# v projected behind q and k, denominators inverted by GpSimd, and new orders for filling and draining a decoder's batch loop

### What does this kernel compute?

```python
# attention: 16 heads of 16
q, k, v = x @ Wq.T, x @ Wk.T, x @ Wv.T          # x: layernorm of the input
q, k = rope(q), rope(k)
q, k = elu(q) + 1, elu(k) + 1
# for each t: K_sum += k_t ; KV += k_t v_t^T
# y_t = (q_t . KV) / max(q_t . K_sum, 1e-6)
x = x + Y @ Wo.T
# context: h = rmsnorm(layernorm(x)) @ W_in.T + b_in
#          patches = rmsnorm(ctx), decayed cumulative sum over patches,
#          row plug[t] of it (last patch that has ended at t) is added
x = x + h + depool[plug]
# experts: softmax router, each of 8 experts takes its top 224 of 1792 tokens,
# gelu(x @ W1 + b1) @ W2 + b2, scaled by the router's probability, added to x
```

### Which lines change?

- TensorE: the projection of v stands right behind that of q and k, and the two flips (of x1 and x2) ahead of the scores. ScalarE copies v to vp ahead of the copies of the flips.
- The denominators' maximum and inverse go from VectorE to GpSimd, which takes a power of -1 over 16 columns. VectorE divides q later, after the hit comparison.
- One instruction instead of two for the turned half of the rotation, and two instead of four for the mask; the layout of sm changes with it. The four score banks are one PSUM tensor.
- The rms factor of the context goes from GpSimd's product into the scale of ScalarE's copy of dep.
- Filling (slots up to 0) and draining (slots 14 to 17) have orders of their own on TensorE and VectorE; in slot -2 TensorE runs 14 and 18 matmuls whose result nobody reads.

The new order on TensorE, the functions that it calls being the pieces of the old slot:

```diff
+            def slot(k, j):
+                filling = isinstance(k, int) and k <= 0
+                draining = isinstance(k, int) and k >= B - 2
+                if isinstance(k, int) and k == -2:
+                    keep_array(14)
+                turn_qk(k, j)
+                if not filling:
+                    key_sum(k, j)
+                turn_x(k, j)
+                if has(k - 1) and not (draining and k == B):
+                    output_proj(k - 1, j + 1)
+                decay_rows(k, j)
+                patch_marks(k, j)
+                project_qk(k, j)
+                if filling:
+                    key_sum(k, j)
+                if draining:
+                    scores(k, j)
...
+            def slot(k, j):
+                filling = isinstance(k, int) and k <= 0
+                draining = isinstance(k, int) and k >= B - 2
+                if isinstance(k, int) and k == -2:
+                    keep_array(14)
+                turn_qk(k, j)
+                if not filling:
+                    key_sum(k, j)
+                turn_x(k, j)
+                if has(k - 1) and not (draining and k == B):
+                    output_proj(k - 1, j + 1)
+                decay_rows(k, j)
+                patch_marks(k, j)
+                project_qk(k, j)
+                if filling:
+                    key_sum(k, j)
+                if draining:
+                    scores(k, j)
+                    turn_x2(k, j)
+                    values(k, j, 0)
+                    turn_x1(k, j)
+                    router(k, j)
+                    values(k, j, 1)
+                    if k == B - 1:
+                        output_proj(B - 1, j)
+                    context_in(k, j)
+                    context_rows(k, j)
+                    return
+                project_v(k, j)
+                turn_x1(k, j)
+                turn_x2(k, j)
+                scores(k, j)
+                if isinstance(k, int) and k == -2:
+                    keep_array(18)
+                context_in(k, j)
+                router(k, j)
+                values(k, j, 0)
+                values(k, j, 1)
+                context_rows(k, j)
 
             slots(pe, slot)
```

The rest, cut to its core:

```diff
-        sc = [pb(f"sc{i}", [128, 512]) for i in range(4)]
+        sc_all = pb("sc_all", [128, 4 * 512])
+        sc = [sc_all[:, i * 512:(i + 1) * 512] for i in range(4)]
         tpb
...
-        mask = causal.rearrange("s (c e t) -> s c e t", c=1, e=1).to_broadcast([T, 2, 2, T])
-
-        def raw(q):
-            return sc[q][0:T, 0:4 * T].rearrange("s (c e t) -> s c e t", c=2, e=2)
-
-        def masked(j, q):
-            return sm[:, j % 2].rearrange("s (c q e) t -> s c q e t", c=2, q=4)[:, :, q]
+        mask = causal.rearrange("s (q h t) -> s q h t", q=1, h=1).to_broadcast([T, 2, 4, T])
+
+        def raw(half):
+            return sc_all[0:T, half * 1024:(half + 1) * 1024].rearrange("s (q n) -> s q n", q=2)[:, :, 0:4 * T].rearrange("s q (h t) -> s q h t", t=T)
+
+        def masked(j, half):
+            return sm[:, j % 2, 2 * half:2 * half + 2]
...
-                if n != 1:
+                if n != 1 and not (n == 2 and isinstance(b, int) and b == B - 1):
                     pool.wait_ge(rstd_ready[n], b + 1)
                     pool.sem_inc(pool_passed, 1)
                     pool.tensor_scalar(shifted[:, n, j:j + 1], mv[:, n, j, 0:1], rstd[:, n, j:j + 1], -1.0, ALU.mult, ALU.mult).then_inc(shifted_ready[n], 1)
...
-                if has(k - 2):
+                if has(k - 2) and not (isinstance(k, int) and k == B):
                     norm_power(2, k - 2, (j + 2) % STEP, EPS_LN)
                 if has(k - 1):
 
                     norm_power(1, k - 1, (j + 3) % STEP, EPS_LN * EPS_RMS / (1 + EPS_RMS))
+                if isinstance(k, int) and k == B:
+                    norm_power(2, k - 2, (j + 2) % STEP, EPS_LN)
+                if has(k + 1):
+                    pool.wait_ge(den_ready, k + 2)
+                    pool.sem_inc(pool_passed, 1)
+                    pool.tensor_scalar(den1[:], den[:], EPS_DEN, None, ALU.max).then_inc(den1_ready, 1)
+                    pool.wait_ge(den1_ready, k + 2)
+                    pool.tensor_tensor(rden[:], den1[:], const("minus_one")[0:T].to_broadcast([T, H]), ALU.pow).then_inc(rden_ready, 1)
...
-                    pool.wait_ge(cxr_ready, k + 1)
-                    pool.sem_inc(pool_passed, 1)
-                    pool.tensor_scalar(hp[0:T, j, :], cx[:, j, 0:D], cxr[:, j:j + 1], None, ALU.mult).then_inc(cxn_ready, 1)
-                    pool.wait_ge(cxn_ready, k + 1)
-                    pool.tensor_tensor(hp[0:T, j, :], hp[0:T, j, :], ginit[:], ALU.mult).then_inc(hp_ready, 1)
+                    pool.tensor_tensor(hp[0:T, j, :], cx[:, j, 0:D], ginit[:], ALU.mult).then_inc(hp_ready, 1)
...
+                    act.wait_ge(cxr_ready, k)
+                    act.activation(dep[0:T, (j + 1) % 2, :], tp[1][0:T, 0:T], ACT.Copy, scale=cxr[:, (j + 3) % STEP:(j + 3) % STEP + 1]).then_inc(dep_ready, 1)
...
+            def keep_array(n):
+
+                pe.wait_ge(consts_ready, 1)
+                for _ in range(n):
+                    pe.matmul(sc[3][:, 0:128], ones_b[:], ones_b[:], start=True, stop=True)
...
-                    dve.tensor_tensor(turned[:, :, 0, :], halves[:, :, 1, :], sin(0), ALU.mult)
-                    dve.tensor_tensor(turned[:, :, 1, :], halves[:, :, 0, :], sin(1), ALU.mult).then_inc(rope_done, 1)
-                if isinstance(k, int) and k == -1:
-                    patch_ends()
-                    dve.wait_ge(ld_tab2, 16)
-                    dve.wait_ge(place_ready, 1)
-                    hits_of(k + 1, (j + 1) % STEP)
+                    dve.tensor_tensor(turned, halves[:, :, ::-1, :], sin, ALU.mult).then_inc(rope_done, 1)
...
+            def filling(k, j):
+                stats_x(k, j)
+                if k == SLOT0:
+                    constants_to_bf16()
+                    normalise(0, k + 3, (j + 3) % STEP, xn[:, 0, (j + 3) % STEP, :])
+                if k == SLOT0 + 1:
+                    carry_bytes()
+                rotate(k, j)
+                if k == SLOT0 + 1:
+                    patch_ends()
+                if k == -1:
+                    dve.wait_ge(ld_tab2, 16)
+                    dve.wait_ge(place_ready, 1)
+                if has(k + 1):
+                    key_product(k, j)
+                    denominator(k, j)
+                    divide_q(k, j)
+                    hits_of(k + 1, (j + 1) % STEP)
+                mask_scores(k, j, (0, 1))
+                if k == 0:
+                    fold_gains()
+                count_ends(k, j)
+                exponent_map(k, j)
+                plugs(k, j)
+
+            def slot(k, j):
+                if isinstance(k, int) and k <= 0:
+                    filling(k, j)
+                    return
+                draining = isinstance(k, int) and k >= B - 2
+                if not (draining and k == B):
+                    add_x2(k, j)
+                key_product(k, j)
+                if not (draining and k == B):
+                    aggr_x2(k, j)
+                denominator(k, j)
+                if has(k - 1):
+                    add_x1(k - 1, j + 3)
+                if has(k - 1):
+                    stats_x1(k - 1, j + 3)
+                if has(k - 1):
+                    bn_aggr(1, k - 1, (j + 3) % STEP)
+                if draining and k == B:
+                    add_x2(k, j)
+                    aggr_x2(k, j)
+                stats_x(k, j)
+                if draining:
+                    mask_scores(k, j, (0,))
+                norm_x1(k, j)
+                if draining and k == B + 1:
+                    dve.wait_ge(st_rows[(B - 1) % STEP], 16 * (B // STEP))
+                    normalise(2, B - 1, (B - 1) % STEP, xr[:, (B - 1) % STEP, 0:D])
+                if isinstance(k, int) and k == B:
+                    tables_to_bf16()
+                if has(k + 1):
+                    hits_of(k + 1, (j + 1) % STEP)
+                divide_q(k, j)
+                rotate(k, j)
+                mask_scores(k, j, (1,) if draining else (0, 1))
+                logits(k, j)
+                count_ends(k, j)
+                exponent_map(k, j)
+                plugs(k, j)
+                softmax_scale(k, j)
...
```

More of the change, by code:

```diff
@@ L73, in constants @@
         "minus_half": np.full((128, 1), -0.5),
+        "minus_one": np.full((128, 1), -1.0),
         "t_plus_1": (t + 1)[:, None],
@@ L208, in decoder_layer @@
         kT = sb("kT", [128, 2, 2, T])
-        sm = sb("sm", [T, 2, H, T])
+        sm = sb("sm", [T, 2, 4, 4, T])
         qk = sb("qk", [T, D])
@@ L510, in slot @@
                     act.wait_ge(dep_full, k)
-                    act.activation(dep[0:T, (j + 1) % 2, :], tp[1][0:T, 0:T], ACT.Copy).then_inc(dep_ready, 1)
+                    act.wait_ge(cxr_ready, k)
```

(159 more changed lines are left out.)

### What did one profiled run look like?

How to read it: one execution, slowest core, us unless ns; L and a number is a source line. 1 busy time by engine, 2 the same in 40 slices (tenths; PEclk the granted TensorE clock), 3 DMA queues, 4 the chain that set the end, 5 groups by cost and what they waited for, 6 DMA issues and landing times.

```text
span 345.9 us, 7220 instructions
## 1 busy us (share of the span) xinstructions
PE 278.0 (80%) x2287; PEld 215.6 (62%) x2287; DVE 260.2 (75%) x734; ACT 199.3 (58%) x526; POOL 167.5 (48%) x246
## 2 busy tenths in 40 slices
PE   1567999999999999999977521137999999999992
PEld 1233667666767666667665311013599999999992
DVE  1567889999999999899876527776367887788761
ACT  2223557666676666676644236550297779777960
POOL 4222667766666766666554210001427545745243
PEclk9878999999999999999999655555899999999998
DMA  7999000111210021121011010000147879877422
GB/s 229 267 304 360 30 13 18 41 54 55 54 53 19 35 53 56 54 56 41 14 38 31 17 42 0 1 0 4 52 149 174 258 195 263 202 235 213 100 27 27
DMA packets 23447, 33.17 MB, mean 96 GB/s; under 512 B 2440, under 2 KB 18572, under 8 KB 23308
## 3 DMA queue, kind: packets, MB, share of 16 engines
q1 hardware_dynamic: 20572, 29.08, 27.7%
q0 software_dynamic: 2848, 3.75, 6.2%
HBM read 27.26 MB, written 5.56 MB: 95 GB/s over the span
## 4 chain that ended last, share of the span: by engine, by line
PE 71%; DVE 15%; ACT 4%; issue 4%; DMA 2%; POOL 2%; POOLq 1%; SPq 0%; DVEq 0%; ACTq 0%
PE mm L686 9%; PE mm L738 6%; PE mm L722 5%; PE tp L618 5%; PE mm L820 4%; PE mm L822 4%; PE mm L821 4%; PE sc L806 4%; PE sc L808 4%; PE sc L807 4%; PE sc L697 4%; PE mm L715 3%; PE sc L666 3%; DVE hits L1051 3%; PE mm L744 3%
## 5 line engine op out<-in xcount | busy, mean ns | idle before, releaser
L483 POOL DMA_INDIRECT out<-yo,idx x16 | 33.2, 2077 | 41.0 <-DVE yo L1142 38.9
L469 POOL DMA_INDIRECT xg<-rows,idx x16 | 19.8, 1238 | 47.0 <-DVE idx L1113 39.0
L423 POOL TENSOR_SCALAR spread<-mv 112x1 f32<-112x1 f32 x48 | 14.4, 299 | 54.7 <-DVE mv L914 53.1
L820 PE MATMUL mm<-w_hi,h_hi 128*112 128x256 f32 x128 | 36.6, 286 | 0.1
L686 PE MATMUL mm<-wqkv,xnT 128*112 128x512 f32 x64 | 35.6, 684 | 0.4 <-ACT xnT L508 0.4
L822 PE MATMUL mm<-w_hi,h_lo 128*112 128x256 f32 x128 | 35.8, 279 | 0.0
L821 PE MATMUL mm<-w_lo,h_hi 128*112 128x256 f32 x128 | 35.7, 279 | 0.0
L806 PE MATMUL sc<-x_hi,w_hi 128*128 128x224 f32 x128 | 35.1, 275 | 0.5 <-DVE x_lo L1121 0.5
L1005 DVE TENSOR_TENSOR sm<-sc,tab 112x448 f32<-112x448 f32 x64 | 35.3, 612 | 0.0
L808 PE MATMUL sc<-x_hi,w_lo 128*128 128x224 f32 x128 | 35.1, 274 | 0.0
L807 PE MATMUL sc<-x_lo,w_hi 128*128 128x224 f32 x128 | 35.1, 274 | 0.0
(11 more groups left out here) (190 smaller groups left out, 802.1 us busy)
## 6 DMA issues: line engine op xcount, KB each, us to landing
w1s<-w SPq DMA_DIRECT2D x8, 1024.0 KB, 6.6
w2s<-w SPq DMA_DIRECT2D x8, 1024.0 KB
cx<-ctx_patches SPq DMA_DIRECT2D x16, 224.0 KB, 2.8
rows<-xr SPq DMA_DIRECT2D x16, 115.5 KB, 1.9
out<-xs SPq DMA_DIRECT2D x16, 112.0 KB, 2.4
xs<-x SPq DMA_DIRECT2D x3, 448.0 KB, 8.2
b2r<-b SPq DMA_DIRECT2D x1, 896.0 KB, 11.7
wqkv<-wqkvT SPq DMA_DIRECT2D x1, 768.0 KB, 4.6
```

Of the source, the lines that this page charges most:

```text
L483: pool.indirect_dma_start(out_rows, bass.IndirectOffsetOnAxis(ap=idx[:, h, e:e + 1], axis=0), yo[:, e % EU, h, :], None, compute_op=ALU.ad ...
L820: pe.matmul(got, h_hi[:, c, t], w2_hi[:, s, c, :], start=(c == 0), stop=False)
```

### How fast was the old version?

| | |
|---|---|
| time, median of 3 (lowest to highest) | 351.25 us (348.89 to 352.1) |
| the profiled execution, its own time | 347.68 us |
| its span | 345.9 us |
| busy share: TensorE, VectorE, ScalarE, GpSimd | 80%, 75%, 58%, 48% |
| one slot of the steady loop (projection of q and k at 101.56 and again at 111.86) | 10.30 us |
| 100 to 120 us, busy: TensorE, VectorE, ScalarE, GpSimd | 18.93, 18.66, 12.88, 13.41 us |
| in that loop slot, on the chain: projection of q and k; scores; the two flips; copy of v waited for | 1.77; 0.96; 0.57; 0.5 us |
| granted TensorE clock (share of full): 0 to 18, 18 to 36, 36 to 175 us | 0.92, 0.79, 1.00 |
| granted TensorE clock: 175 to 210, 210 to 346 us | 0.75, 0.86 |
| slot 1 of the pipeline begins at about | 37.4 us |
| last slot's router has its result, ranking begins at about | 205.5 us |

### What happened to the run time?

The edit cost 25.3% of the run time.

The changed kernel takes 438.03 us (median of 10 runs, 436.39 to 440.12), against 349.05 us for the kernel before beside it: the ratio is 1.253, with a 95% interval of 1.247 to 1.258. It is a quarter slower.

A forecast was written before the change was run, and what follows sets the result against it. The prediction saw TensorE (some 9.7 us) and VectorE (about 9.6) near the limit of a 10.30 us slot, VectorE becoming the limit. It summed 351.25 - 4 (loop) - 4 (filling) - 6 (draining) to about 337.5 us, range 329 to 346.

The forecast's parts named there:

- a gain of 14 us: Whole kernel: loop about 4 us, filling about 4 and draining about 6 faster, from 351.25 to about 337.5 us.
- I expect 16 columns to stay near 1 to 1.5 us, hidden mostly behind the hit comparison: Loop, GpSimd's power for q's division: 16 columns 1 to 1.5 us, one 0.57, mostly hidden behind VectorE's hit comparison.
- the sum: Whole kernel: 351.25 - 4 (loop) - 4 (filling) - 6 (draining), about 337.5 us.
- the rival: Loop: each power column costs 0.34 us, VectorE waits some 4 us more a slot; near 395 us; slower by over 1%: 0.08.
- The prediction's slower side: Loop: inversion over 5 us, VectorE waits some 4 us more in 14 slots; near 395 us; slower by over 1%: 0.08.
- The loop's gain of 0.2 to 0.4 us a slot: Some 14 slots: v projected earlier covers its copy, VectorE loses work but waits for GpSimd; about 4 us gained.
- Filling: Start: key sums behind the projection, places moved into the wait for GpSimd and ScalarE, dummy matmuls ahead; about 4 us gained.
- Draining: End: values leave the chain in two slots, last output projection and normalisation start earlier, last flip's lead shortens; about 6 us.

### Why was the prediction wrong?

The forecast was a gain of 14 us, and the kernel became 89 us slower. The main cause is GpSimd's power of -1 over 16 columns. With the maximum and the inverse put back on VectorE, and every other part of the change kept, the kernel took 348.34 us against 348.21 before, ratio 1.000 (0.996 to 1.004); with them moved to GpSimd alone, in the old order, it took 469.47.

**The step that failed: "I expect 16 columns to stay near 1 to 1.5 us, hidden mostly behind the hit comparison".** That was the price put on GpSimd's power, and VectorE's comparison of hits was to cover most of it. It took 3.04 us. One column took a median of 0.64 in the same place, so 15 more columns cost 2.40, or 0.16 us each, where the forecast allowed 0.03 to 0.06. Nor was it hidden: in a slot of the loop VectorE stood idle for 2.83 us of its 3.08. The profile before had the warning, a power of one column at 0.57 us where an add of one column took 0.23; I read the difference as mostly fixed. On VectorE the same 16 columns are a reciprocal of 0.23 us. The Trainium skill, GPSIMD Engine Reference, section 3.1, measures about 2.6 cycles per element for a tensor_tensor add on GpSimd; by that, at the 1.2 GHz it uses there, 15 more columns of an add would be an estimate of 0.03 us. The power's 2.40 us are some 70 times that: here an add's price could not stand in for a power's.

**What it does to a slot.** VectorE runs its program in order: division, rotation, masks. It waited 48.4 us over 16 slots for the power. TensorE then waited 3.25 us for the masks, and its clock, 1.00 throughout the loop before, had a mean of 0.81. The steps between the kernels that were run, each against the one above it:

| kernel | us | step |
|---|---|---|
| before | 348.2 | |
| all changed, inverse on VectorE | 348.3 | orders, v, merged instructions: 0.1 |
| power and maximum on GpSimd, power one column wide | 366.9 | hand-over: 18.5 |
| 16 columns, clock kept by unread matmuls | 409.5 | width: 42.6 (16 x 2.4 us of power is 38.4) |
| the change | 438.0 | lost clock: 28.5 |

The steps hold in this sequence only: in the old order the same power and maximum cost 121 us (469.5 - 348.2), since there VectorE divides q ahead of normalising x1. And the width still holds some lost clock, as the unread matmuls begin only in slot 2: with them the first output projection came at 48.1 us, with the narrow power at 43.7.

**The clock was left out of the sum, and of the rival too.** The prediction's slower side, which it held unlikely, had the right mechanism: columns that each cost time, and VectorE waiting for them. It gave that 0.34 us a column and 4 us a slot, and ended at 395 us. The columns cost half of that, and the time was still 43 us higher: 28.5 us are the clock, as a wait of TensorE was priced as its length only; about 11 are the gains elsewhere that it counted and that did not come (the forecast's 337.5 against 348.3); and the waits themselves came to 61 us (18.5 and 42.6) against 56 (14 slots of 4). Counted from 393.5, to which its terms add up, these three make the difference. With 36 unread matmuls in TensorE's gap the granted clock rose from 0.81 to 0.98 and 28.5 us came back, with the power and VectorE's wait unchanged. The Trainium skill, TensorE: Matmul & The Clock Gate, Part 1, says that the throttled state is the default and "activity releases the throttle"; this run, with its rise from 0.81 to 0.98, agrees.

**The hand-over counted as free.** The narrow power still cost 18.5 us. In that kernel VectorE waited 10.1 us for it over 15 slots. The rest lies on GpSimd: the two instructions stand in its program ahead of the norm of x and the rotation's sum, whose results ScalarE and VectorE need within the same slot. On the chain of waits they take 1.29 us (103.29 to 104.58), and a slot there took about 11.1 us (the sum of x1 starts at 100.76 and again at 111.82) against 10.45. Not all of it is the loop: the first output projection came at 43.7 us, against 37.7 with the inverse on VectorE. This is read from the traces; no run moved the two instructions inside GpSimd's program.

**The loop's gain of 0.2 to 0.4 us a slot did not come either.** It was to come from projecting v earlier, so that TensorE no longer waits for its copy, and from less work on VectorE. The copy of v did leave TensorE's chain. But with the inverse on VectorE the slot was 10.45 us, and 10.30 before: the chain passed to another ring, from VectorE's statistics through GpSimd's norms and rotation sum, ScalarE's two maps and VectorE's phi. The prediction named TensorE and VectorE as limits by their busy time and left GpSimd's and ScalarE's own work, 13 of 20 us each, out of the sum; a ring of dependences over four engines does not show in busy shares. This is read from the chain of waits and was not tested by shortening the ring.

**Filling: forecast 4 us, got 0.8** (first output projection at 38.5 before, 37.7 with the inverse on VectorE). It was to come from the key sums behind the projection, the patch places moved into a wait, and unread matmuls ahead. The work did come earlier: the projection of q and k in slot 0 started at 25.01 us on the chain of waits, where it had started at 29.77. Nearly all of that lead was lost again behind it, in slot 0. First the chain with the inverse on VectorE, then the one before:

```profile
25.01 3.52 PE mm L707 x4
...
29.84 0.34 DVE qk L1020
...
31.97 0.42 DVE hit L964
32.39 1.01 DVE sm L1088
...
33.54 2.62 PE mm L773 x32
```

```profile
29.77 3.06 PE mm L686 x4
...
33.88 0.33 DVE rot_b L996
34.20 1.07 DVE sm L1005 x2
```

The larger part is the new order. With the key sums moved behind the projection on TensorE, VectorE does the key product, the denominators, the division and the hits between the rotation and the masks, 2.55 us (29.84 to 32.39); before, it had done the denominators and the division while TensorE projected, and the masks followed the rotation at once. The rest is slower matmuls: the projection took 3.52 us where it had taken 3.06, the 32 matmuls of the first values 2.62 where they took 1.93, and the granted clock from 18 to 36 us was 0.69 where it was 0.79. The unread matmuls stand in slot -2, ahead of all this; the clock from 0 to 18 us was 0.97 with them, 0.92 before. Whether they cost the clock that was missing later was not tested.

**Draining: forecast 6 us shorter, was 1.5 longer.** The values were to leave the chain of waits, and the last output projection and normalisation to start earlier. The values stayed on it: in the new order it goes, in slot 14, through the scores, both masks and the second half of the values, and in slot 15 through the scores, one mask and both halves. In slot 16 the flip of x2 waits for a norm. From the kernel with the inverse on VectorE (start, us, piece):

```profile
175.11 1.08 PE sc_all L720 x16
176.19 1.07 DVE sm L1088
...
178.33 1.01 DVE sm L1088
...
179.39 0.96 PE mm L773 x16
180.35 1.05 PE mm L753 x4
...
190.32 0.44 DVE xs L1046
...
193.68 1.62 POOL rstd L427
...
197.61 0.91 PE sc_all L760 x4
198.53 1.88 PE mm L753 x4
...
201.30 0.44 DVE xs L1008
```

Putting x1 ahead of x2 in slot 16 made x2 of the batch before late, and the context projection (L753) stands behind that x2's router on TensorE, so the last context projection waits for it. From the last sum of x1 to the last sum of x2 it took 11.0 us (190.32 to 201.30), where it had taken 7.8 (190.53 to 198.29); 1.0 of that is a norm's power that took 1.62 us in place of 0.57. The part that the forecast had right is small: from there to the flip of the router's probabilities it took 6.6 us in place of 7.2. This is read from the chain, and no run put back one order alone.

### What carries over to other kernels?

Price a GpSimd function by an instruction of the same function and the same number of columns: where a power of one column costs 0.34 us more than an add of one, treat that difference as possibly per column before moving a wider one off VectorE, above all when VectorE did it in 0.23 us. Where TensorE runs at the full clock with hardly a gap, a new wait of 3 us costs more than 3 us; here the clock was 28.5 of 89 us. And before counting what a removed wait gives, follow the chain that comes next through all engines, not their busy shares.

### What did the hardware show beside that?

A power of one column on GpSimd takes about 0.6 us, but in slot 16 it took 1.61. Timelines of the changed kernel there, GpSimd first and then VectorE:

```profile
280.57 0.45 POOL L425 TENSOR_SCALAR spread<-mv 112x1 f32<-112x1 f32 x1 [0.42 <-DVE mv L998]
281.10 1.61 POOL L427 TENSOR_TENSOR rstd<-spread,tab 112x1 f32<-112x1 f32 x1
```

```profile
281.20 0.27 DVE L987 CAST own_h<-tab 128x224 f16<-128x224 f32 x1
281.38 0.16 DVE L988 CAST pick_h<-tab 128x8 f16<-128x8 f32 x1
281.46 1.22 DVE L989 CAST digits_b<-tab 112x2048 bf16<-112x2048 f32 x1
```

GpSimd's power ends at 282.71, just when VectorE's cast of 2048 columns ends (282.68). The same happens in the kernel with the inverse on VectorE (1.62 at 193.68 on its chain). The Trainium skill, SBUF — State Buffer, section "Who interferes with whom", says that casts of VectorE can take the port pair that it shares with GpSimd for a whole instruction; this pair of rows agrees. The casts stand in slot 16 in the kernel before too, but there GpSimd's powers of that slot are over at 193.03 us and the first cast starts at 193.39. The new order moves the norm of x2 behind that of x1 on GpSimd, and so beside the casts: in all four kernels with the new order this power took 1.61 us, in the two with the old order none of the 48 took over 0.97.
